# A Mamba mixing step on all 256 tokens, transposed, with segment sums from a VectorE scan

### What does this kernel compute?

```python
x = x + mamba(layernorm(x))        # the change lies here
x = x + cross_attention(layernorm(x), ctx)
x = x + ffn(layernorm(x))          # weights and activations rounded
# in mamba, of x @ in_proj_w.T = z, xBC, dt
xs, B, C = split(silu(conv(xBC)))
dt = softplus(dt + dt_bias); dA = exp(dt * A)
def step(S, inp):
    S = dA_t * S + xdt_t[..., None] * B_t
    y_t = einsum("bhpn,bn->bhp", S, C_t)
y = y + D * xh
y = y * silu(z)
y = y * rsqrt(mean(y * y) + 1e-5) * norm_w
return y @ out_proj_w.T
```

### What does the change do?

The segment sums no longer come from TensorE. dt*A is transposed, copied, stored to DRAM by one DMA, and spread from there to all 128 partitions by two more. VectorE scans it: state = (state + dt*A) * mask, with a mask that is zero up to the partition's own token, so each of six scans per sequence (128 x 512) gives segment sums of all 256 tokens. ScalarE exponentiates in SBUF and GpSimd multiplies by B.C. TensorE then holds the inputs of a head (128 x 64) stationary and streams 256 columns of decay, two heads into the two halves of the output partitions; a second product of 128 columns adds the late tokens. The result is transposed already, so the transposes, the edge products and the copies of the inputs are gone. The gates are computed transposed as well. The mean square is summed by GpSimd and two one-column products. The step lists of all engines are new.

```diff
+SEGMENTS = [(0, 0, 2), (0, 2, 4), (1, 0, 4), (0, 4, 6), (0, 6, 8), (1, 4, 8)]
+NS = len(SEGMENTS)
...
+            def spread(b):
+                sp_.wait_ge(*at(dta_copied, b, 1))
+                sp_.wait_ge(*at(dta_spread, b))
+                sp_.wait_ge(*at(late_spread, b))
+                sp_.dma_start(scratch.rearrange("h c t -> (h c) t"), dta_rows[:, :]).then_inc(dta_stored[0], 16)
+                sp_.wait_ge(*at(dta_stored, b, 16))
+                sp_.wait_ge(*at(segment_sum, b))
+                sp_.dma_start(dta_all[:, :, :], scratch.rearrange("h c t -> h (c t)").partition_broadcast(P)).then_inc(dta_spread[0], 16)
+                sp_.dma_start(dta_late[:, :, :], scratch[:, 1, :].partition_broadcast(P)).then_inc(late_spread[0], 16)
...
+            def decayed(u):
+                def step(b):
+                    late, h0, h1 = SEGMENTS[u]
+                    mix = cb[:, 2 * P:3 * P] if late else cb[:, 0:TOKENS]
+                    pool.wait_ge(*at(decay_exp, b, u + 1))
+                    pool.wait_ge(*at(cb_ready, b, 1))
+                    part = segment((decay_all, decay_late), u)
+                    pool.tensor_tensor(part, part, mix[:, None, :].to_broadcast([P, h1 - h0, P if late else TOKENS]),
+                                       ALU.mult).then_inc(decay_ready[0], 1)
+                return step
+            def m21(b):
+                pool.wait_ge(*at(y_squares, b, 2))
+                pool.tensor_tensor(ysq[:, 0:2, :], ysq[:, 0:2, :], ysq[:, 2:4, :], ALU.add).then_inc(squares_sum[0], 1)
+                pool.wait_ge(*at(squares_sum, b, 1))
+                pool.tensor_tensor(ysq[:, 0, :], ysq[:, 0, :], ysq[:, 1, :], ALU.add).then_inc(squares_sum[0], 1)
...
+            def gates(g):
+                def step(b):
+                    pe.wait_ge(*at(taps, b, 6 + 5 + g))
+                    for i in range(2):
+                        m = 2 * g + i
+                        for k in range(ND):
+                            last = pe.matmul((A0, A1)[g][:, i * TOKENS:(i + 1) * TOKENS], w_in[:, k, m * P:(m + 1) * P], xnT[:, k, :],
+                                             start=(k == 0), stop=(k == ND - 1))
                     last.then_inc(z_psum[0], 1)
                 return step
@@ -649,16 +667,7 @@
                 pe.wait_ge(*at(softplus, b, 16))
                 pe.wait_ge(*at(taps, b, 12 + 5))
...
+                pe.transpose(A2[0:HEADS * NT, 0:P], dta[:, :, :].rearrange("p h c -> p (h c)"), ident[:, :]).then_inc(dta_psum[0], 1)
             def m13(b):
@@ -668,55 +677,48 @@
                 pe.matmul(A3[:, TOKENS:TOKENS + P], xbcT[:, NI, P:TOKENS], xbcT[:, NI + 1, P:TOKENS],
                           start=True, stop=True).then_inc(cb_psum[0], 1)
...
             def turn_inputs(t):
                 def step(b):
-                    pe.wait_ge(*at(decay_exp, b, t + 1))
-                    pe.wait_ge(*at(xbc_ready, b, NX))
+                    pe.wait_ge(*at(z_ready, b, t + 1))
+                    pe.wait_ge(*at(xbc_ready, b, NI))
                     for k in range(NI):
                         last = pe.transpose((A0, A1)[t][:, k * P:(k + 1) * P], xbcT[:, k, t * P:(t + 1) * P], ident[:, :])
                     last.then_inc(xt_psum[0], 1)
                 return step
...
+            def mix_states(g):
+                def step(b):
+                    pe.wait_ge(*(at(dta_copied, b, 1), at(cb_ready, b, 1))[g])
+                    pe.wait_ge(*at(xdt_ready, b, NT))
+                    pe.wait_ge(*at(decay_ready, b, 3 * (g + 1)))
+                    for m in range(2):
+                        for i in range(2):
+                            h = 4 * g + 2 * m + i
+                            pe.matmul((A2, A3)[g][HDIM * i:HDIM * (i + 1), m * TOKENS:(m + 1) * TOKENS],
+                                      xdt[:, 0, h * HDIM:(h + 1) * HDIM], decay_all[:, h, :], start=True, stop=False)
+                        for i in range(2):
+                            h = 4 * g + 2 * m + i
+                            last = pe.matmul((A2, A3)[g][HDIM * i:HDIM * (i + 1), m * TOKENS + P:(m + 1) * TOKENS],
+                                             xdt[:, 1, h * HDIM:(h + 1) * HDIM], decay_late[:, h, :], start=False, stop=True)
                     last.then_inc(y_psum[0], 1)
                 return step
...
+            def m22(b):
+                pe.wait_ge(*at(squares_sum, b, 2))
+                pe.wait_ge(*at(xdt_ready, b, 1))
+                for t in range(NT):
+                    last = pe.matmul(A0[:, t:t + 1], ysq[:, 0, t * P:(t + 1) * P], ones[:, 0:1], start=True, stop=True)
+                last.then_inc(norm_psum[0], 1)
             def mix_out(t):
                 def step(b):
                     if t == 0:
                         pe.wait_ge(s_fold, 4)
-                        pe.wait_ge(*at(y_sum, b, 2))
-                    pe.wait_ge(*at(ygT_ready, b, t + 1))
+                        pe.wait_ge(*at(xdt_ready, b, NT))
+                        pe.wait_ge(*at(yg_ready, b, 2))
                     for k in range(NI):
-                        last = pe.matmul(A3[:, t * DIM:(t + 1) * DIM], ygT[:, k, t * P:(t + 1) * P], w_out[:, k, :],
+                        last = pe.matmul(A1[:, t * DIM:(t + 1) * DIM], ygT[:, k, t * P:(t + 1) * P], w_out[:, k, :],
                                          start=(k == 0), stop=(k == NI - 1))
                     last.then_inc(mix_psum[0], 1)
...
-            def m13(b):
-                act.wait_ge(*at(edge_psum, b, 1))
-                act.activation(edge[:, :, :], A2[:, 0:2 * HEADS].rearrange("p (a h) -> p a h", a=2), ACT.Exp).then_inc(edge_ready[0], 1)
+            def gate_tanh(g):
+                def step(b):
+                    act.wait_ge(*at(z_psum, b, g + 1))
+                    act.wait_ge(*at(yg_ready, b))
+                    act.activation(zgate[:, 2 * g:2 * g + 2, :], (A0, A1)[g][:, :].rearrange("p (m t) -> p m t", m=2), ACT.Tanh,
+                                   scale=0.5).then_inc(z_tanh[0], 1)
+                return step
+            def m12(b):
+                act.wait_ge(*at(dta_psum, b, 1))
+                act.wait_ge(*at(dta_stored, b))
+                act.activation(dta_rows[:, :], A2[0:HEADS * NT, 0:P], ACT.Copy).then_inc(dta_copied[0], 1)
             def decays(u):
                 def step(b):
...
+                    act.wait_ge(*at(segment_sum, b, u + 1))
+                    part = segment((decay_all, decay_late), u)
+                    act.activation(part, part, ACT.Exp).then_inc(decay_exp[0], 1)
+                return step
+            def gated_squares(g):
+                def step(b):
+                    act.wait_ge(*at(yg_ready, b, g + 1))
+                    act.wait_ge(*at(y_psum, b, 1))
+                    act.activation(ysq[:, 2 * g:2 * g + 2, :], ygT[:, 2 * g:2 * g + 2, :], ACT.Square).then_inc(y_squares[0], 1)
...
+            def segment_sums(u):
+                def step(b):
+                    late, h0, h1 = SEGMENTS[u]
+                    dve.wait_ge(*at((dta_spread, late_spread)[late], b, 16))
+                    dve.wait_ge(*at(norm_psum, b))
+                    dve.tensor_tensor_scan(segment((decay_all, decay_late), u).rearrange("p h t -> p (h t)"),
+                                           segment((dta_all, dta_late), u).rearrange("p h t -> p (h t)"),
+                                           beyond[:, late, :], 0.0, ALU.add, ALU.mult).then_inc(segment_sum[0], 1)
                 return step
...
             def m14(b):
                 dve.wait_ge(*at(cb_psum, b, 1))
...
+                dve.wait_ge(*at(decay_ready, b))
+                dve.tensor_tensor(cb[:, :], A3[:, 0:3 * P], since[:, :], ALU.mult).then_inc(cb_ready[0], 1)
             def step_inputs(c):
                 def step(b):
-                    dve.wait_ge(*at(xt_ready, b, c + 1))
+                    dve.wait_ge(*at(xt_psum, b, c + 1))
+                    dve.wait_ge(*at(y_psum, b))
                     dve.tensor_tensor(xdt[:, c, :].rearrange("p (h d) -> p h d", h=HEADS),
-                                      xt[:, c, :].rearrange("p (h d) -> p h d", h=HEADS),
+                                      (A0, A1)[c][:, :].rearrange("p (h d) -> p h d", h=HEADS),
                                       dt[:, c, :, None].to_broadcast([P, HEADS, HDIM]), ALU.mult).then_inc(xdt_ready[0], 1)
                 return step
...
+            def add_skip(g):
+                def step(b):
+                    dve.wait_ge(*at(y_psum, b, g + 1))
+                    dve.wait_ge(*at(mix_psum, b))
+                    for i in range(2):
+                        m = 2 * g + i
+                        dve.scalar_tensor_tensor(yT[:, m, :], xbcT[:, m, :], col("D", m),
+                                                 (A2, A3)[g][:, i * TOKENS:(i + 1) * TOKENS], ALU.mult, ALU.add).then_inc(y_sum[0], 1)
+                return step
+            def gated(g):
+                def step(b):
```

(128 more changed lines are left out.)

152 lines of the change are left out of this document (39 added, 113 removed), and 57 rows, old and new, of tables (LAST, ORDER).

### What does the profiler show before the change?

How to read it: one execution, slowest core, us unless ns; L and a number is a source line. 1 busy time by engine, 2 the same in 40 slices (tenths; PEclk the granted TensorE clock), 3 DMA queues, 4 the chain that set the end, 5 groups by cost and what they waited for, 6 DMA issues and landing times.

```text
span 723.1 us, 10233 instructions
## 1 busy us (share of the span) xinstructions
PE 631.1 (87%) x3458; PEld 422.6 (58%) x3466; DVE 513.5 (71%) x1325; ACT 409.0 (57%) x1003; POOL 137.9 (19%) x142
## 2 busy tenths in 40 slices
PE   2967899979998899979999899989999899976755
PEld 2554657746675656746675566746675566744442
DVE  2876587679857887688847887688857796663445
ACT  1744486267736486266846487276845486265703
POOL 1241032101501024200501023400512022200000
PEclk9989999999999999999999999999999999998986
DMA  8400000000000001000000000000000000000000
GB/s 323 166 30 0 1 1 30 0 7 10 30 2 0 15 2 30 0 1 16 1 30 0 15 1 1 29 1 16 1 30 0 16 1 1 1 0 1 0 15 15
DMA packets 10851, 15.25 MB, mean 21 GB/s; under 512 B 688, under 2 KB 9264, under 8 KB 10800
## 3 DMA queue, kind: packets, MB, share of 16 engines
q1 hardware_dynamic: 10800, 14.61, 5.8%
HBM read 12.51 MB, written 2.10 MB: 20 GB/s over the span
## 4 chain that ended last, share of the span: by engine, by line
PE 55%; issue 18%; DVE 15%; ACT 5%; POOL 5%; DMA 1%; SPq 0%; POOLq 0%; DVEq 0%; ACTq 0%
PE bank L600 10%; PE bank L834 5%; PE bank L809 5%; PE bank L782 4%; PE bank L719 4%; PE bank L795 4%; PE bank L692 3%; PE bank L643 3%; PE bank L660 2%; PE bank L625 2%; DVE conv L1234 2%; PE bank L592 2%; PE bank L858 2%; PE bank L583 2%; POOL steps L515 2%
## 5 line engine op out<-in xcount | busy, mean ns | idle before, releaser
L1055 ACT ACTIVATE pbuf<-bank,negmax 128x256 f32<-128x256 f32 x192 | 89.2, 477 | 18.4 <-DVE negmax L1398 15.9
L1398 DVE TENSOR_REDUCE negmax<-bank 128x4 f32<-128x1024 f32 x48 | 58.7, 1223 | 35.8 <-PE bank L782 35.8
L1065 ACT ACTIVATE pbuf<-bank 128x512 f32<-128x512 f32 x96 | 58.0, 604 | 33.9 <-PE bank L795 33.8
L1234 DVE SCALAR_TENSOR_TENSOR conv<-bank,cols,conv 128x255 f32<-128x255 f32 (+1 forms) x144 | 64.2, 470 | 3.8 <-ACT conv L924 3.6
L795 PE MATMUL bank<-ident,pbuf 128*128 128x128 f32 x384 | 60.9, 281 | 6.7 <-ACT pbuf L1065 3.8
L795 PEld LDWEIGHTS bank<-ident,pbuf 128*128 128x128 f32 x384 | 43.5, 143 | 34.4 <-issue 28.1
L994 ACT ACTIVATE kn<-bank,k_shift,k_rstd 128x512 f32<-128x512 f32 x16 | 12.5, 779 | 87.3 <-DVE k_shift L1176 87.3
L782 PE MATMUL bank<-kT,qT 64*128 64x256 f32 x384 | 55.1, 406 | 3.2 <-ACT pbuf L1055 3.0
L515 POOL TENSOR_TENSOR steps<-upto,dta 128x1024 f32<-128x1024 f32 x16 | 32.8, 2064 | 130.2 <-DVE dta L1222 130.2
L809 PE MATMUL bank<-pbuf,vals 128*64 128x256 f32 x384 | 50.3, 390 | 0.0
L625 PE MATMUL bank<-xnT,w_in 128*128 128x256 f32 x192 | 48.5, 397 | 0.8
(11 more groups left out here) (208 smaller groups left out, 1341.6 us busy)
## 6 DMA issues: line engine op xcount, KB each, us to landing
x_sb<-in_x SPq DMA_DIRECT2D x8, 256.0 KB, 2.7
c_sb<-in_ctx SPq DMA_DIRECT2D x8, 256.0 KB, 3.0
out<-y_out SPq DMA_DIRECT2D x8, 256.0 KB, 2.2
w_in<-in_in_proj_t SPq DMA_DIRECT2D x1, 1288.0 KB, 7.0
pbuf<-in_w_gate_t SPq DMA_DIRECT2D x1, 1024.0 KB, 14.1
qbuf<-in_w_up_t SPq DMA_DIRECT2D x1, 1024.0 KB, 13.6
hid<-in_w_down_t SPq DMA_DIRECT2D x1, 1024.0 KB, 14.4
w_k<-in_wk SPq DMA_DIRECT2D x1, 768.0 KB, 8.7
```

The lines of the kernel that those rows point to most:

```text
L1055: last = act.activation(prob[:, n % 2, t, :], (C0, C1)[n % 2][:, t * TOKENS:(t + 1) * TOKENS], ACT.Exp, bias=negmax[:, n, t:t + 1], accum_ ...
L1065: act.activation(probT[:, n % 4, :, :], C2[:, :].rearrange("p (j t) -> p j t", j=NT), ACT.Copy).then_inc(probT_ready[0], 1)
L1234: dve.scalar_tensor_tensor(conv[:, m, back:TOKENS], (A2, A3, A0, A1, A2, A3)[m][:, 0:TOKENS - back], col("conv_w", m * TAPS + k), conv[:, ...
L1398: dve.tensor_reduce(negmax[:, 2 * p:2 * p + 2, :], C01[:, :, :].rearrange("p h (t j) -> p h t j", t=NT), op=ALU.max, axis=AX.X, negate=Tru ...
```

### What were the times without the change?

| what | value |
|---|---|
| median of 3 runs | 726.84 us (726.4 to 727.82) |
| profiled execution | 725.12 us, span 723.1 us |
| busy share of the span: PE, DVE, ACT, POOL | 87%, 71%, 57%, 19% |
| chain that ended last: PE, issue, DVE | 55%, 18%, 15% |
| PE transposes of the gated result (L708), whole kernel | 9.1 us |
| PE gates (L643), 32 products of 512 columns | 30.9 us |
| PE xBC projection (L625), 96 products of 256 columns | 48.5 us |
| DVE skip, gating and edge passes (L1302, L1307, L1312, L1317, L1321) | 10.9 + 5.5 + 5.5 + 5.3 + 5.5 us |

### What did the forecast say?

The prediction took TensorE to set the pace in steady state. From 726.8 us it took 37 saved and added 5 for sequence 0, giving 695, then said 692 as the new lists may pack better; range 674 to 712.

### Faster or slower?

Change in run time: +3.9%.

The changed kernel takes 753.88 us (752.74 to 757.09) against 726.84 us: a ratio of 1.0386, 95% interval 1.0366 to 1.0406, so 27 us slower. The profiled executions took 725.12 and 757.09 us, with spans of 723.1 and 755.6 us, 32.5 us apart; the one of the kernel after is the longest of its five, so some 5 us of these 32.5 are scatter.

The account below looks back on a forecast made before the run.

Parts of the forecast that it names:

- GpSimd stays far from full: GpSimd, busy 14.31 of 80 us, trades 32.8 us of steps for 48 products of half that length or less.
- VectorE's work: VectorE loses 22.2 and 32.7 us, gains 48 scans and some 31 us of other passes: 9 to 43 us more.
- the one to two times of the estimate: A VectorE scan of 512 costs once to twice an elementwise pass of that length, 33 to 67 us for 48.
- nearly as full as TensorE: VectorE in steady state gains at most 5.4 us a sequence, reaching about 67 of 74 us.
- TensorE's saving: TensorE loses 80.3 us of work and gains mixing and small products, leaving about 49 us saved, 6.1 a sequence.
- The mixing was sized at 26 us: TensorE's new mixing costs about 3.2 us a sequence, 26 over the kernel, sized from attention products of 0.262 us.
- 85% of the saving reaches the span: Seven sequences of TensorE's saving count in full, 43 us; 85% of that, 37 us, shortens the span.
- the forecast's sum of 695: Whole kernel: 726.8 - 37 + 5 = 695 us, before allowing for better packing of the new lists.
- The start: Sequence 0 has little to hide behind; store, spread and the chain of scan, exponential and product add some 5 us.
- The way to slower that was named: Scans of over 2 us each make VectorE the bound, kernel about 740 us; slower was given 0.07.

### Why was the prediction wrong?

The prediction was 692 us with a range of 674 to 712, and the kernel took 753.88 us, slower by 27 us instead of faster by 35. Of the 62 us between the two, about 35 are the scans and the products that the change put on VectorE and GpSimd, and about 27 are saved work of TensorE that would not have shortened the kernel even without them.

**The main cause of the slowdown.** The change puts six scans of 128x512 on VectorE and six products of that size on GpSimd at the same time, and the two engines hold each other up. With the products cut to 8 columns a head, and VectorE's own work untouched, VectorE's busy time fell from 553.9 to 523.5 us and the kernel from 753.88 to 726.56. With the products kept at full size but taken out of what TensorE waits for, the kernel stayed at 757.59 us. So the 27 us that the products cost are the stall of VectorE, not the latency of the products. It takes the load of the scans as well: with the scans made plain copies, and the products whole, the kernel took 723.57 us, and with both cuts 718.79. Scans and products crowd the same stretch, the last three of the six maxima of a sequence's heads, which took 17.5 us of a period after, 13.7 with both cuts and 16.9 before.

**"GpSimd stays far from full": true, and the wrong question.** GpSimd was busy for 22% of the span. Its products were sized at half of an old pass of 2.06 us or less and took 1.26 us alone, 1.58 in the mean, 75.8 us in all. But their price was what they did to VectorE: a pass over 128x2 went from 0.17 to 0.94 us in the mean, the pass that normalises the context (`cn`, 128x256) from 0.41 alone to 0.91, the scans from 1.21 to 1.46. The trace of before already had the sign of it: the same `cn` had a mean of 0.77 us, and VectorE's product of the decay with B.C one of 1.39 us where most took 1.22. The sum had no term for this; that is the step that turned a small gain into a loss.

**VectorE's work: the size was right, its place was not looked at.** The forecast was 9 to 43 us more; the profile shows 40.4, of which 30.4 went when GpSimd's products were cut short. A scan costs 1.21 us alone, about 1.75 times the 0.69 us of an elementwise pass of that length, within the one to two times of the estimate. But it was judged as a share of a whole period, "nearly as full as TensorE". In the stretch from 205 to 215 us VectorE was busy for 9.84 of 10 us, and while it worked off the scans and `cn`, TensorE stood idle for 1.97 us and the granted clock of that stretch was 0.86.

**TensorE's saving: smaller in time than in work.** 49 us were expected off its busy time and 15.6 came off; with both cuts 31.9. The mixing was sized at 26 us: with both cuts it was busy for 26.4, after for 33.5, since part of it then ran at about half speed. So the size of the mixing holds at the full clock. Products that the change leaves alone took longer as well: the k and q transposes were busy for 26.0 us before, 29.8 with both cuts and 31.3 after. The rest of the 49 was not taken apart.

**"85% of the saving reaches the span": the step that failed even without the scans and products.** With both nearly gone the kernel took 718.79 us, 8 us under the kernel before and 24 above the forecast's sum of 695. TensorE was busy for 31.9 us less in that run than before, and the span was 7.1 us shorter; 6.6 of these lie in the start, and six whole periods took 491.76 us against 492.15. So of a saving counted at 85%, next to nothing reached the steady state. From 120 to 600 us TensorE was idle for 52.4 us against 32.2 before. In the period that was taken apart the last part of the heads got shorter by 3.2 us, but the first three maxima took 19.34 us against 18.37 and the stretch without heads 48.5 against 47.1. TensorE's 93% share before did not mean that it set the pace: heads, convolution and feed-forward hand work back and forth between engines, and where TensorE's work ended sooner it waited. Ahead of the transposes of the hidden layer it waited 2.85 and 1.30 us in one sequence for VectorE's rounding, where it had been 0.63 and 1.13 before, and 27.6 us over the kernel against 16.0. How much of this is due to the new step lists and how much to the work that stayed was not separated.

**The start.** 5 us were allowed for sequence 0. Its mixing began 14.1 us later (54.58 against 40.51), the first maximum of its heads 7.2 us later. The DMA round trip, which was a part of that allowance, wasn't what held it: with the spread issued before this sequence's dt*A was there, from other data, the mixing still began at 54.26 us and the whole kernel took 752.17. It was again scans beside products, and weight passes of 2.2 us between them, which had taken 1.28 and 1.23 us before: with both cuts the mixing began at 43.9 us, and the first maximum 4.8 us sooner than before. TensorE's granted clock from 30 to 60 us fell from 0.89 to 0.66 meanwhile.

**The way to slower that was named** had the right engine and the wrong reason: scans of over 2 us each. Those beside a product did take up to 2.29 us, but 1.21 alone.

### What carries over to other kernels?

Before work is moved to VectorE or GpSimd, look at which of their instructions will run at the same time. Here passes between SBUF tiles were held up on both sides, and reductions from PSUM were not; 75.8 us of products on a GpSimd that is 22% busy cost VectorE 30.4 us and the kernel 27.3. Ask of every stretch of a pipeline which wait ends last there: a mean busy share of 93% says nothing on how much of a saving comes through. A cut that leaves most of the new work out (copies for scans, 8 columns for 256) shows before any tuning about how much a change can bring with its step lists as they are; here that was 8 us, not 37.

### What did the runs show of the hardware that was not expected?

- A VectorE instruction over 128x2 elements took 1.20 us instead of 0.17 when a product of GpSimd of 1.26 us had begun 0.09 us ahead of it; a scan that began 0.11 us behind a product took 2.29 us instead of 1.21. Both lost about 1.05 us, little less than a product takes, though one is seven times as long as the other.
- The cost goes both ways: GpSimd's product of 128x512 took 1.26 us alone and 2.19 beside a scan.
- VectorE's reductions from PSUM kept their 1.2 us beside GpSimd.
- A scan of 128x512 takes 1.21 us, an elementwise pass of that size 0.69 and a copy in SBUF 0.42.
- TensorE lost speed after short waits. Behind the 1.97 us of idle time for `cn`, which ended at 211.65 us, its granted clock was 0.59 from 212 to 213 us and 0.50 from 213 to 215. The 256-column products of the first two head pairs took 1.12 and 1.07 us; those 3.8 us after the first took 0.60 us each. With both cuts TensorE waited 0.34 us at that place, and the same products took 0.65 and 0.60 us. These are the two levels of the clock, 1.2 and 2.4 GHz:

```profile
213.09 1.12 PE L697 MATMUL bank<-decay_all,xdt 128*64 128x256 f32 x4
...
216.91 0.60 PE L697 MATMUL bank<-decay_all,xdt 128*64 128x256 f32 x4
```
